# Two-layer decoder, two groups of sequences: keys' wait inside the first scores' step, second sequence's exponentials in three units, new order

### What is the reference?

```python
x = _layernorm(x + _L0_attn_ref(x, ...))               # linear attention
x = _layernorm(x + _L0_xattn_ref(x, ctx_768, ...))     # softmax, keys from the context
x = _layernorm(x + _L0_ffn_ref(x, ...))                # shared + 7 experts, top 1
x = _layernorm(x + _L1_attn_ref(x, ...))               # softmax, keys from x, window 64
x = _layernorm(x + _L1_xattn_ref(x, ctx_768, ...))     # softmax, keys from the context
x = _layernorm(x + _L1_ffn_ref(x, ...))                # shared + 8 experts, top 2

# each softmax attention
q, k, v = split_heads(x @ Wq), split_heads(src @ Wk), split_heads(src @ Wv)
attn = softmax(q @ k.T * scale)          # over 128 keys, for each of 16 heads
x_out = (attn @ v).reshape(...) @ Wo
```

### Which lines change?

Three things. In the self attention (`not s.cross`) the wait for the three key transfers was a step of its own, after the values' step; it now stands in the first step of `score`. The transposed scores and exponentials of a group's second sequence (b = 1) come in three units, of two banks, one and one, where there were two units of two; the product with the values goes head block by head block, in four steps for each sequence where there were two, and the banks of its results swap places. And the order strings of all five queues are new: TensorE's has 482 steps for 458, with 128 fills for 132.

```diff
+EXP_UNITS = [(0, 0, 2), (0, 2, 2), (1, 0, 2), (1, 2, 1), (1, 3, 1)]
...
-            def score_T_pair(s, b, hf):
-                return s.pair[0 if b == SEQS - 1 else hf]
+            def score_T_banks(s, u):
+                return (s.pair[0][:], s.pair[1][:], s.pair[0][:], s.pair[1][:, 0:1, :], s.pair[0][:, 0:1, :])[u]
 
             def heads(s, b):
-                to = s.pair[1][:, b, 0:2 * N]
+                to = s.pair[1][:, 1 - b, 0:2 * N]
...
                     values(g, s)
-                    yield
-                    pe.wait_ge(s.k_in.sem, s.k_in.at(3 * 16))
-                    g.spare = g.bank[0]
                 yield
...
                 def score(b, halves):
                     g.spare = None
                     if b == 0:
+                        pe.wait_ge(s.k_in.sem, s.k_in.at(3 * 16))
                         pe.wait_ge(s.v_sb.sem, s.v_sb.at(1))
                         pe.wait_ge(s.q_in.sem, s.q_in.at(3 * 16))
...
-                def score_T(b, hf):
+                def score_T(u):
+                    b, j0, n = EXP_UNITS[u]
...
-                        pe.wait_ge(s.exp.sem, s.exp.at(1 if hf == 0 else HALVES + 1))
+                        pe.wait_ge(s.exp.sem, s.exp.at(u - 1))
...
-                def probs_v(b, hf):
-                    pe.wait_ge(s.exp.sem, s.exp.at(max(HALVES, HALVES * b + hf + 1)))
+                def probs_v(b, j, exps):
+                    pe.wait_ge(s.exp.sem, s.exp.at(exps))
...
-                score_T(0, 0)
-                score_T(0, 1)
-                score_T(1, 0)
-                probs_v(0, 0)
-                probs_v(0, 1)
-                score_T(1, 1)
-                probs_v(1, 0)
-                probs_v(1, 1)
+                for u in range(4):
+                    score_T(u)
+                for j in range(2):
+                    probs_v(0, j, 2)
+                score_T(4)
+                for j in range(2, NJ):
+                    probs_v(0, j, 2)
+                for j in range(NJ):
+                    probs_v(1, j, 5 if j == 3 else 4)
```

More of the change, by code:

```diff
@@ L84 @@
     "SP":
-        "220022211222001212200222112222000000111100001100111111",
+        "220022112220021122200122212222000000111100010100111111",
     "PE":
[L87 to L91, removed]
+        "2222222222222222222222022222220010200100101011101101222122102022212221222222220222202220220102222122"
+        "2122210011020000000000011202111111011100000100122200010000000001000000001111100110011100111111111111"
+        "0000000000000100000000000000000000000111110000111111111011100011111111111111111101111110011101111100"
+        "1000010011000010002200021022101221222212110110110111011110010211100000100001000220222221222212221221"
+        "0222110010010010111000111111001001020222200120011111221122222211121111222211211211",
     "ACT":
-        "0000102022111201102121220012122202202200010222211111000000010100000001001001001000100011111111101001"
-        "1111111011000010110001111101000101011000011100101011111111",
+        "0000100222211101102121022011222200221220010010222211110000000000101001111010111100000000000011111010"
+        "0111111110110000010110001111110100010001110011010101010011111111",
     "POOL":
-        "01202022112022210122222222222200010000000000001001001000100011101111111111111111110100000010111111",
+        "01202022112020122122222222222200000100000011011011110000000000001101111111111111110100000010111111",
     "DVE":
-        "2000001010010111110100110110000111010000000110110001011010010000000000000111000110001000010000111100"
-        "1011111111001111101110011011011111001110000000110110001101111111001000001101010000010010110010101010"
+        "2000001001010111110100111010000111100000000101000100100110110001000011111011011111000000000000000011"
+        "1000101111000111111110011101011111110010000000111010001011111111001000001110100000000011110010101010"
         "0100011101111111111111111",
@@ L223, in __init__ @@
                 s.max_in = [sig(of + f"max_in{b}", 16) for b in range(SEQS)]
-                s.t_ps, s.exp = sig(of + "t_ps", SEQS * HALVES), sig(of + "exp", SEQS * HALVES)
+                s.t_ps, s.exp = sig(of + "t_ps", len(EXP_UNITS)), sig(of + "exp", len(EXP_UNITS))
                 s.pv, s.rden, s.att = sig(of + "pv", SEQS), sig(of + "rden", SEQS), sig(of + "att", SEQS)
@@ L540, in maxima_T @@
                     g.spare = g.bank[3]
-                def score_T(b, hf):
-                    if b == 0 and hf == 1:
+                def score_T(u):
+                    b, j0, n = EXP_UNITS[u]
+                    if u == 1:
                         g.spare = None
-                    if hf == 0:
+                    if u in (0, 2):
                         pe.wait_ge(s.max_in[b].sem, s.max_in[b].at(16))
                     if b == 0:
-                        pe.wait_ge(s.max.sem, s.max.at(HALVES + hf + 1))
-                        if hf == 1:
+                        pe.wait_ge(s.max.sem, s.max.at(HALVES + u + 1))
+                        if u == 1:
                             pe.wait_ge(s.maxT.sem, s.maxT.at(SEQS))
                     else:
-                        pe.wait_ge(s.exp.sem, s.exp.at(1 if hf == 0 else HALVES + 1))
-                    to = g.score_T_pair(b, hf)
+                        pe.wait_ge(s.exp.sem, s.exp.at(u - 1))
+                    if u == 4:
+                        g.spare = g.bank[0]
+                    to = g.score_T_banks(u)
                     if s.windowed:
-                        for i in range(2):
+                        for i in range(n):
                             mm(to[:, i, :], masks[:, 2 * NG * N:], masks[:, NG * N:2 * NG * N], start=True, stop=True)
                     for i in range(NG):
-                        for k in range(2):
-                            r = SLOT * (2 * hf + k)
+                        for k in range(n):
+                            r = SLOT * (j0 + k)
                             last = mm(to[:, k, i * N:(i + 1) * N], g.k_stack[r:r + SLOT, i, b * N:(b + 1) * N],
@@ L567, in score_T @@
                     last.then_inc(s.t_ps.sem, 1)
-                def probs_v(b, hf):
-                    pe.wait_ge(s.exp.sem, s.exp.at(max(HALVES, HALVES * b + hf + 1)))
-                    g.spare = None if b == 1 and hf == 0 else g.bank[0] if b == 1 else g.bank[3]
+                def probs_v(b, j, exps):
+                    pe.wait_ge(s.exp.sem, s.exp.at(exps))
                     num, den = g.heads(b)
                     a = CONST["sum"][0]
[L575 to L582, removed]
+                    for i in range(NG):
+                        mm(den[SLOT * i:SLOT * (i + 1)], const[:, a + SLOT * j:a + SLOT * (j + 1)], g.probs[:, b, j, i, :],
+                           start=j == 0, stop=j == NJ - 1, skip_group_check=True)
+                    for i in range(NG):
+                        last = mm(num[SLOT * i:SLOT * (i + 1)], g.v_pad[:, b, NJ * i + j, :], g.probs[:, b, j, i, :],
+                                  start=False, stop=j == NJ - 1, skip_group_check=True)
+                    if j == NJ - 1:
                         last.then_inc(s.pv.sem, 1)
@@ L598, in softmax @@
                 yield
-                score_T(0, 0)
-                yield
-                score_T(0, 1)
-                yield
-                score_T(1, 0)
-                yield
-                probs_v(0, 0)
-                yield
-                probs_v(0, 1)
-                yield
-                score_T(1, 1)
-                yield
-                probs_v(1, 0)
-                yield
-                probs_v(1, 1)
-                yield
+                for u in range(4):
+                    score_T(u)
+                    yield
+                for j in range(2):
+                    probs_v(0, j, 2)
+                    yield
+                score_T(4)
+                yield
+                for j in range(2, NJ):
+                    probs_v(0, j, 2)
+                    yield
+                for j in range(NJ):
+                    probs_v(1, j, 5 if j == 3 else 4)
+                    yield
                 for b in range(SEQS):
@@ L750, in softmax @@
                     yield
[L751 to L756, removed]
+                for u, (b, j0, n) in enumerate(EXP_UNITS):
+                    sc.wait_ge(s.t_ps.sem, s.t_ps.at(u + 1))
+                    act_fn(g.probs[:, b, j0:j0 + n].rearrange("p j g n -> p (j g n)"),
+                           g.score_T_banks(u).rearrange("p j n -> p (j n)"), ACT.Exp, scale=SCALE).then_inc(s.exp.sem, 1)
+                    yield
                 if following:
```

### What did one profiled run look like?

One profiled execution on the slowest core, in us unless ns is written; L12 is line 12 of the kernel. 1 busy time (PEld: TensorE's weight loads), 2 busy tenths in 40 slices (PEclk: granted clock), 3 DMA queues, 4 the chain that ended last, 5 costly groups with the idle time before them and its releaser, 6 DMA issues.

```text
span 222.4 us, 5366 instructions; the slowest of 8 cores (220.1 to 222.6 us)
## 1 busy us (share of the span) xinstructions
PE 198.5 (89%) x2104; PEld 151.2 (68%) x2104; DVE 139.7 (63%) x401; ACT 91.6 (41%) x238; POOL 81.5 (37%) x110
## 2 busy tenths in 40 slices
PE   7988699899979999999989993989998799999790
PEld 3456344588859998999987773754786458867460
DVE  0467826846784487466547552387665596799783
ACT  2186340665536555545642452021564028305200
POOL 9438764615046567656452310010001102222311
PEclk9999969999999999999999998599999999999997
DMA  5929738430003300000120003022002200000000
GB/s 103 281 89 219 202 129 218 149 101 4 3 3 94 112 3 0 0 4 1 54 90 0 6 0 119 25 71 77 4 1 77 74 1 4 4 0 0 24 1 24
DMA packets 10249, 13.20 MB, mean 59 GB/s; under 512 B 1584, under 2 KB 7664, under 8 KB 10224
## 3 DMA queue, kind: packets, MB, share of 16 engines
q1 hardware_dynamic: 10224, 12.87, 20.0%
HBM read 7.78 MB, written 0.26 MB: 36 GB/s over the span
## 4 chain that ended last, share of the span: by engine, by line
PE 59%; DVE 16%; DMA 9%; SPq 5%; ACT 4%; issue 4%; POOL 1%; ACTq 0%; DVEq 0%; POOLq 0%
PE pair L671 10%; PE pair L692 7%; PE pair L564 5%; PE pair L577 5%; PE pair L415 5%; DMA k_stack<-parts 5%; PE pair L580 4%; PE pair L530 4%; PE pair L417 4%; PE pair L416 4%; DMA work<-in_ctx 3%; DVE row_max L978 2%; DVE work L1094 2%; PE pair L560 2%; DVE x L1085 2%
## 5 line engine op out<-in xcount | busy, mean ns | idle before, releaser
L852 POOL TENSOR_TENSOR work<-work 128x256 f32<-128x256 f32 (+1 forms) x58 | 42.5, 732 | 53.9 <-DVE work L1094 49.3
L415 PE MATMUL pair<-xT_hi,w_lo 128*128 128x256 f32 (+1 forms) x116 | 37.7, 325 | 3.6 <-DVE work L1094 2.8
L671 PE MATMUL pair<-plain,work 128*128 128x128 f32 (+2 forms) x264 | 38.8, 279 | 0.6 <-DVE x L1085 0.5
L692 PE MATMUL pair<-busy 128*128 128x512 bf16 x132 | 37.9, 409 | 1.3 <-POOL busy L806 1.3
L775 ACT ACTIVATE work<-pair 128x256 f32<-128x256 f32 (+1 forms) x58 | 22.2, 383 | 39.7 <-PE pair L417 39.4
L1094 DVE SCALAR_TENSOR_TENSOR work<-work,pair 128x256 f32<-128x256 f32 (+1 forms) x58 | 23.7, 416 | 21.4 <-ACT work L776 21.2
L671 PEld LDWEIGHTS pair<-plain,work 128*128 128x128 f32 (+2 forms) x264 | 33.2, 189 | 3.8 <-issue 3.4
L978 DVE TENSOR_REDUCE row_max<-pair 128x8 f32<-128x1024 f32 x24 | 28.5, 1221 | 7.9 <-PE pair L530 7.8
L416 PE MATMUL pair<-xT_hi,w_hi 128*128 128x256 f32 (+1 forms) x116 | 32.6, 281 | 0.0
L417 PE MATMUL pair<-xT_lo,w_hi 128*128 128x256 f32 (+1 forms) x116 | 32.5, 280 | 0.0
L813 POOL TENSOR_TENSOR rstd<-var,half 128x2 f32<-128x2 f32 x12 | 8.3, 690 | 64.7 <-DVE var L901 64.7
(11 more groups left out here) (129 smaller groups left out, 258.2 us busy)
## 6 DMA issues: line engine op xcount, KB each, us to landing
raw<-in_split SPq DMA_DIRECT2D x8, 352.0 KB, 5.0
k_stack<-parts SPq DMA_DIRECT2D x18, 128.0 KB, 2.1
q_stack<-parts SPq DMA_DIRECT2D x18, 128.0 KB, 2.1
plain<-in_plain SPq DMA_DIRECT2D x3, 384.0 KB, 4.3
plain<-in_plain SPq DMA_DIRECT2D x2, 320.0 KB, 4.4
raw<-in_split SPq DMA_DIRECT2D x2, 320.0 KB, 4.6
plain<-in_plain SPq DMA_DIRECT2D x2, 256.0 KB, 2.7
plain<-in_plain SPq DMA_DIRECT2D x1, 392.0 KB, 3.9
```

Source lines behind the costliest of these rows:

```text
L415: mm(out, wl, hi, start=True, stop=False)
L671: last = mm(g.DOWN[e % 2][:, b * C:(b + 1) * C], g.hidden[r0:r0 + rows, v % DEEP, b * N:(b + 1) * N], W(wname)[r0:r0 + rows, col:col + C], ...
L692: mm(to, busy[:, 0:128], busy[:], start=True, stop=True)
L852: po.tensor_tensor(g.hidden[0:n, i, :], g.gate[0:n, i, :], g.up[0:n, i, :], ALU.mult).then_inc(s.hid.sem, 1)
```

### How long did it take before?

| | us |
|---|---|
| median of 3 runs (lowest to highest) | 226.0 (225.31 to 226.47) |
| the profiled execution's own time | 225.1 |
| spans of the 8 cores in it | 220.1 to 222.6 |
| busy on the page's core, of 222.4: TensorE matmuls | 198.5 (89%) |
| VectorE | 139.7 (63%) |
| ScalarE | 91.6 (41%) |
| GpSimd | 81.5 (37%) |
| mean granted TensorE clock, lowest to highest core | 0.970 to 0.989 |

### What was expected?

TensorE, busy for 89% of the span, was taken to bound the kernel except where its queue stands still. The sum 226.0 - 5.3 + 0.5 gave about 221.2 us; predicted 221.0 us, range 218.0 to 225.0 us.

### Faster or slower?

The kernel now needs 3.1% more time.

The changed kernel takes 233.0 us (median of 5 runs, 230.6 to 238.2) where the kernel before takes 226.0 us; the ratio is 1.031, with a 95% interval of 1.025 to 1.038. It is slower by 7 us, where 5 us less was forecast.

What follows compares the result with a forecast made beforehand.

Steps and rivals of the forecast that it cites:

- The wait for the keys and the low clock behind it: Group 1's key wait at 136.3 us: closing it saves 3.6 us of wait and 1.7 us of slow clock, 5.3 us.
- The split: Of the 5.3 us, 3.6 us is the key wait and 1.7 us the slow clock on 64 small matmuls behind.
- The units: Three exponential units for the second sequence shorten waits perhaps 0.3 us each time, add ScalarE's fixed cost six times; counted nothing.
- The order of the first layer changes as well, with the same matmuls and four fills fewer; I set 0.5 us against it: First layer's new order, same matmuls and four fills fewer: set at 0.5 us of added time.
- The way to the other side: Reshuffled first layer opens an equal wait with low clock behind (3.6 + 1.7 us), ending near 227.5 us; slower: 0.08.

### Why was the prediction wrong?

The change makes the kernel slower by 7.0 us (226.0 to 233.0) because its new order, put on last and then worth about 7 us, makes TensorE run at the lower of its two clock levels in two places, and because its one-bank units, worth 5 us in the old order, use up all that moving the wait gives back. Put on one after the other, the wait takes the time from 226.0 to 221.0 us, the units take it back to 226.0 us, and the order takes it to 233.0 us. The parts do not simply add: in the new order, units of two banks in place of the one-bank ones gained nothing (233.2 us). That the order costs clock and not work shows when each core's span is multiplied by its mean granted clock, an estimate of its span at the full clock: the middle one of the cores has 218.3 us with the wait and the units in the old order and 217.8 us with the new order, while its span grew from 221.3 to 225.9 us.

Point by point:

- **The wait for the keys and the low clock behind it were worth 5.3 us: right in the sum.** The forecast was that group 0's products would run under the transfer, at the full clock, for 3.6 us of wait and 1.7 us of slow clock. With the wait moved alone the kernel took 221.0 us, 5.0 us less (ratio 0.987, with an interval of 0.973 to 1.001), and the products ran without a stop. The split was not borne out: span times clock of the middle core fell by 4.3 us, more than the 3.6, and two of the 8 cores before had kept the full clock behind the stop.
- **The units were counted as nothing: wrong, by 5.0 us.** The prediction looked at ScalarE's fixed cost and took TensorE's matmuls as the same in number, thus in time. With the units put on in the old order the kernel took 226.0 us. The 192 transposed score matmuls kept TensorE busy for 17.9 us in place of 15.1 us: the four of a one-bank unit all use one block of 32 rows and one PSUM bank and take 0.59 us, as long as the eight of a two-bank unit that go in pairs through two blocks and two banks. Another 1.4 us were waits for exponentials. The trace before held a hint: eight of these matmuls took 0.59 us there, while four of the same size over all 128 rows (line 671) took 0.44 us, so the eight were not going one by one.
- **"The order of the first layer changes as well, with the same matmuls and four fills fewer; I set 0.5 us against it": wrong, and this step turned the sign.** The new order puts group 1's second row maxima of the first cross attention, with a wait of 0.87 us for VectorE, ahead of group 0's products, between small matmuls and with no fill beside it. Behind that wait the granted clock fell to half on all 8 cores, for 6.8 us on five and 10.2 us on three (on one of these 0.59, 0.50 and 0.63 in three stretches of 4 us, where the kernel before has 1.00), and on that core the first experts began 4.8 us later. Four fills in that wait kept the clock at 1.00 there on all cores; with the second layer in the old order they took the middle core of the eight from 226.4 to 222.9 us and the time from 230.6 to 228.3 us. In the whole change the same four fills gave no better time (234.2 us), as three cores then had 14 to 24 us of low clock after 175 us.
- **The metric is the slowest core, and the prediction reckoned with one core only.** With the new order of the second layer single cores, not always the same ones, are at the lower clock for 7 us and more near 190 us. Single cores had such stretches with the wait moved alone too (three of 8, 6.8 us), but the slowest core stood 2.9 us above the middle one there. In the changed kernel it stood 5.0 us above the middle one, and 2.6 us with the second layer's old order put back, which took the time from 233.0 to 230.6 us.
- **The way to the other side was named with the right kind of cause and too small a size.** It was a wait opened by the reshuffled first layer with the low clock behind it, at 227.5 us, with a chance of 0.08 for slower. The wait itself was only 0.87 us, not the 3.6 us supposed: the low clock, not the wait, was the price. And the units and the slowest core's distance were not in it.

What stays open: whether the first low clock follows the 0.87 us without work or the long row of small matmuls without fills around it, and why one of 8 cores kept the full clock behind the same stop when the units had two banks; why the one-bank units cost 5 us in the old order and nothing in the new one; the old order of the first attention with the new one behind it still had low-clock stretches of 3.4 to 6.8 us on 5 of 8 cores; and the kernel with the second layer in the old order and the four fills, at 228.3 us, is still 2.3 us above the one with the old order throughout. What in the new second layer's order brings the low clock on some cores and not on others was not taken apart.

### What carries over to other kernels?

Where matmuls use only 32 rows, count the blocks of rows (and the banks) that alternate, not the instructions: here a smaller unit that left only one of each took as long as the larger one. When an order of steps is changed, look in the new order for a short wait that stands between small matmuls without anything to fill it, and price it by the clock that may fall behind it, not by its own length. And with the slowest of eight cores as the metric, look at the spread of the cores besides the middle one: a change can cost only there.

### What did the runs show of the hardware?

A stop of 0.87 us of TensorE was followed by 6.8 to 10.2 us at 1.2 GHz on all 8 cores, although TensorE was busy at 100% of the 12 us around it and behind (46 to 58 us on core 5); a stop of the same 0.87 us 5 us earlier, with four fills right behind it, was not followed by any, in the changed kernel or in the one before. The stop alone does not decide: with units of two banks, one of 8 cores kept the full clock behind it. In the kernel before, the low level came behind a stop of 3.6 us on six of 8 cores. Busy time of TensorE in the profile thus did not tell its clock: the stretch of matmuls that use 31 or 32 rows, around the stop, read as fully busy.
